# Moving five stages of a Mamba block's hand-written order by up to one state

## The chip, the cores and the metric

The kernel runs on one core of a Trainium2 chip. The metric is the device time in microseconds (us): the median of three runs of the kernel before, 1044.56 (1044.49 to 1044.77). Beside it stands one profiled execution, from which all durations are read.

The engines are TensorE (PE; PEld is its weight load), VectorE (DVE), ScalarE (ACT) and GpSimd (POOL); SyncE (SP) issues the transfers. Each runs its own list of instructions in order, and they meet through semaphores.

## What is computed

The input is x of 16 sequences x 512 positions x 128 channels in float32. A Mamba layer with its own residual is wrapped in two normalizations, then follows a gated feed-forward with another residual:

```python
h  = layernorm(layernorm(x), gamma, beta)
xz = h @ in_proj_w.T;  xin, z = split(xz)            # 256 channels each
xc = silu(causal_depthwise_conv(xin, 4 taps) + conv_b)
dt, B, C = split(xc @ x_proj_w.T, [8, 16])           # 8, 16 and 16 wide
dt = softplus(dt @ dt_proj_w.T + dt_proj_b)
# for each of 16 states s and each channel:
#   h_s[l] = exp(dt[l] * A_s) * h_s[l-1] + dt[l] * xc[l] * B_s[l]
y  = sum_s h_s * C_s + xc * D
a  = layernorm(x) + (y * silu(z)) @ out_proj_w.T
x1 = x + layernorm(a)
f  = layernorm(x1);  g = previous position of f
r  = sigmoid((mu_r*f + (1-mu_r)*g) @ W_r.T)
k  = square(relu((mu_k*f + (1-mu_k)*g) @ W_k.T))
out = x1 + layernorm(f_ffn),  f_ffn = r * (k @ W_v.T)
```

## The kernel before

A unit is one of the 16 sequences. Its 256 inner channels lie as two halves of 128 partitions, its 512 positions along the free dimension. The recurrence runs state by state, so there are 16 x 16 = 256 steps t; step t is state t mod 16 of unit t // 16. In the text "state 4" is every step with t mod 16 = 4. Each step passes through four engines:

- ScalarE makes the decay factors `da` = exp(dt * A_s) in PSUM, one half at a time (line 518). There is one `da` buffer for each half, so the next is made only after the scan that reads it.
- VectorE makes `dbu` = dt * xc * B_s two steps ahead (line 590), except in states 0, 3, 6, 8 and 12, whose `dbu` GpSimd makes four steps ahead (line 318). Then it scans both halves, `h` (line 662).
- GpSimd multiplies by C_s, `prod` (line 312).
- TensorE adds `prod` into `y_acc` with an identity matrix, three steps behind (line 715). Ahead of state 0's sum it writes the skip term xc * D there (line 711), which waits until VectorE has read the unit before out of `y_acc` and gated it (`yg`, line 601).

All other work of a unit is spread over neighbouring steps by a table. `AT` gives each stage an offset and a slot: the stage of unit u stands at step 16 u + offset. `POINT_AT` does the same for the points at which the four normalizations' statistics are turned into scales. `MOVED` gives single stages of the first two units another place. An engine's loop goes through the steps and issues at each slot what the table has there. On ScalarE slot 0 lies between the two `da` of a step and slot 1 behind the second. On VectorE slot 0 lies ahead of the step's `dbu` and scans, slot 1 between the scans, slot 2 behind them. On TensorE slot 0 lies ahead of the step's sum and slot 1 behind it. A stage that stands early in the list waits at the head of its engine, with everything behind it.

The stages that the text speaks of: `xproj` (TensorE, line 733) projects xc to dt, B and C of a later unit; `low` (ScalarE, line 363) copies that out of PSUM; `bc_store` writes it to memory, from where the rows of B and C come back, two states at a time, broadcast to all partitions (`bc`, line 284). `dt0` and `dt1` (line 750) and `soft` (ScalarE, two softplus between two table loads, lines 404 to 408) make dt. `hn` (line 389) normalizes the input, `ht` turns it to `hT` for the convolution (line 773). `silu` and `tanh` share one block between two table loads (lines 485 to 503). `outproj` (line 758) is the projection of `yg`, `take_v` (VectorE, line 609, four instructions) adds the residual to it and frees its PSUM bank, `bn_attn` makes its statistics, `log_var` and `rstd` (ScalarE) the scale r, `shift` (GpSimd, line 304) the product of mean and r, and `x1_scale` (ScalarE, line 389, x<-v,shift,r) applies both. `key`, `gate` and `value` (line 741) belong to the feed-forward, `take_o` (line 623) takes their product.

These matrix products share two PSUM banks, `misc`: the list of all fills in table order alternates between them, and each waits until the fill two before it in that list has been emptied.

Of the kernel before, what the change touches and what calls it, by code (L numbers as in the profile page):

```python
# [46 lines left out]

    "dtu": (-6, 0), "x1_add": (30, 0), "out_add": (71, 0),

    "hn": (-26, 0), "ht": (-22, 0), "conv_out0": (-19, 0), "conv_out1": (-17, 0), "z_out0": (-16, 0),  # L50
    "z_out1": (-15, 0), "silu": (-14, 1), "low": (-12, 0), "soft": (-9, 0), "dtu_copy": (-2, 1),
    "x1_scale": (27, 0), "f_scale": (44, 1), "ft": (47, 1), "key_out": (49, 0), "key_sq": (49, 1),
    "tanh": (50, 1), "o_scale": (69, 0),

    "bn_front": (-46, 1), "bn_mid": (34, 1), "gate_y": (18, 2), "take_o": (52, 0), "bn_out": (52, 2),
    "take_v": (21, 2), "bn_attn": (23, 1),

    "value": (51, 0), "xproj": (-13, 1), "outproj": (20, 0), "dt0": (-11, 0), "dt1": (-10, 0), "front_tr": (-23, 0),
    "conv0": (-21, 0), "conv1": (-19, 0), "back_tr": (46, 1), "key": (48, 0), "z0": (-17, 1), "z1": (-16, 1),
    "gate": (49, 1),  # L60
}

POINT_AT = {"log_var": (-39, 0), "rstd": (-39, 1), "shift": (-39, 0)}

MOVED = {
    ("front_tr", 0): (-25, 0), ("ht", 0): (-24, 0), ("conv0", 0): (-23, 0), ("conv1", 0): (-21, 0),
# [12 lines left out]
PLACED = {}  # L79
for stages, count in ((AT, UNITS), (POINT_AT, POINTS)):  # L80
    for name, (offset, slot) in stages.items():
# [18 lines left out]
def unit_at(name, t, slot=0):  # L100
    return PLACED.get((name, t, slot))


def pool_makes_at(t):
    made = t + POOL_AHEAD
    return [made] if 0 <= made < STEPS and by_pool(made) else []


def by_pool(t):
    return t > 0 and t % S in POOL_STATES  # L110


def pool_made(t):
    return sum(by_pool(i) for i in range(t + 1))
# [6 lines left out]
def wait(engine, semaphore, value):  # L121
    if value > 0:
        engine.wait_ge(semaphore, value)


def mamba_sandwich(nc, x, ln_gamma, ln_beta, in_proj_w, conv_w, conv_b, x_proj_w, dt_proj_w,
# [6 lines left out]
    with ctx:  # L133
        def sb(name, shape, dt=FP32):
            return ctx.enter_context(nc.sbuf_tensor(name, shape, dt))

        def sem(name):
            return ctx.enter_context(nc.semaphore(name))
# [35 lines left out]
        hn = sb("hn", [P, TILES, P])  # L174
        hT = sb("hT", [P, L])
        xz = sb("xz", [P, XZ_RING, 2, HALVES, L])
        low = sb("low", [P, L])
# [21 lines left out]
        shift = sb("shift", [P, STAT_RING, 16])  # L199
# [18 lines left out]
        bn_front, bn_attn, bn_mid, bn_out = sem("bn_front"), sem("bn_attn"), sem("bn_mid"), sem("bn_out")  # L218
# [9 lines left out]
        def x_ready(engine, u):  # L228
            engine.wait_ge(x_in[u % X_RING], 16 * (u // X_RING + 1))

        def bc_ready(engine, t):
            g = t // PER_GROUP
            engine.wait_ge(bc_in[g % BC_RING], 16 * (g // BC_RING + 1))

        def dt_ready(engine, u):
            for half in range(HALVES):
                engine.wait_ge(drained[bank_of(f"dt{half}", u)], count_of(f"dt{half}", u))

        def b_row(t):
            return bc[:, t // PER_GROUP % BC_RING, 0, t % PER_GROUP].unsqueeze(1).to_broadcast([P, HALVES, L])  # L240

        def c_row(t):
            return bc[:, t // PER_GROUP % BC_RING, 1, t % PER_GROUP].unsqueeze(1).to_broadcast([P, HALVES, L])
# [51 lines left out]
        @block.gpsimd  # L295
        def _(pool):
            nc.gpsimd.memset(ident[:], 0.0).then_inc(ident_made, 1)
            pool.wait_ge(ident_made, 1)
            nc.gpsimd.affine_select(out=ident[:], in_=ident[:], compare_op=ALU.not_equal, fill=1.0,
                                    base=0, pattern=[[-1, P]], channel_multiplier=1).then_inc(ident_made, 1)  # L300

            def shift_of(p):
                pool.wait_ge(rstd_made, p + 1)
                nc.gpsimd.tensor_tensor(shift[:, p % STAT_RING], neg_mean[:], r[:, p % STAT_RING, 0:16],  # L304
                                        ALU.mult).then_inc(shift_made, 1)

            for t in range(FIRST, LAST):
                if 0 <= t < STEPS:
                    pool.wait_ge(scanned, 2 * t + 2)
                    bc_ready(pool, t)  # L310
                    wait(pool, y_added, t + 1 - PROD_RING)
                    nc.gpsimd.tensor_tensor(prod[:, t % PROD_RING], h[:, t % H_RING], c_row(t),  # L312
                                            ALU.mult).then_inc(prod_made, 1)
                for made in pool_makes_at(t):
                    bc_ready(pool, made)
                    pool.wait_ge(dtu_made, made // S + 1)
                    wait(pool, scanned, 2 * (made + 1 - DBU_RING))
                    nc.gpsimd.tensor_tensor(dbu[:, made % DBU_RING], dtu[:], b_row(made),  # L318
                                            ALU.mult).then_inc(dbu_pool, 1)
                p = unit_at("shift", t)  # L320
                if p is not None:
                    shift_of(p)
                u = unit_at("dtu", t)
                if u is not None and u > 0:
                    dt_ready(pool, u)
                    pool.wait_ge(silu_made, u + 1)
                    wait(pool, dtu_copied, u)
                    wait(pool, dbu_pool, pool_made(S * u - 1))
                    nc.gpsimd.tensor_tensor(dtu[:], dt[:, u % 2], xz[:, u % XZ_RING, 0],  # L329
                                            ALU.mult).then_inc(dtu_made, 1)  # L330
                u = unit_at("x1_add", t)
                if u is not None:
                    pool.wait_ge(x1_scaled, u + 1)
                    x_ready(pool, u)
                    nc.gpsimd.tensor_tensor(x1[:, u % X1_RING], x1[:, u % X1_RING], xr[:, u % X_RING],
                                            ALU.add).then_inc(x1_made, 1)
                u = unit_at("out_add", t)
                if u is not None:
                    pool.wait_ge(o_scaled, u + 1)
                    nc.gpsimd.tensor_tensor(o[:, u % 2], o[:, u % 2], x1[:, u % X1_RING],  # L340
                                            ALU.add).then_inc(out_made, 1)
# [497 lines left out]
```

## Time and profile before

| what | value |
|---|---|
| median of the runs | 1044.56 us |
| profiled execution, its own time | 1042.27 us |
| its span, first to last instruction | 1040.5 us |
| mean granted TensorE clock | 0.957 of full speed |
| VectorE busy | 874.8 us, 948 instructions |
| GpSimd busy | 857.7 us, 410 instructions |
| TensorE busy | 837.4 us, 2387 instructions |
| ScalarE busy | 700.6 us, 1174 instructions |

Busy time is the sum of the instructions' durations; rows of one engine overlap a little, so start distances are somewhat shorter than durations. The rows further down are from the list of waits (who waited for whom, summed), from timelines (instructions in order of time, equal neighbours merged, with the idle time of the engine ahead of them in brackets) and from tables by stretch.

### The profile page before, as it was taken

How to read it: one execution, taken by the hardware profiler on the slowest of the kernel's cores; microseconds unless marked ns; L12 is line 12 of the kernel's file. 1: busy time of each engine (PE TensorE's matmuls, PEld its weight loads, DVE VectorE, ACT ScalarE, POOL GpSimd, SP SyncE). 2: the span in 40 equal slices, each digit the busy share in tenths (PEclk: the TensorE clock that was granted, in tenths of full speed). 3: DMA queues.
4: the chain of work that ended last, by engine and by line, in shares of the span. 5: the costliest groups of instructions: out<-in, count | busy, mean ns of one | idle time of the engine just before them, and what ended most of it. 6: DMA issues, size and time to landing. Idle time of an engine off the chain costs nothing.

```text
span 1040.5 us, 9074 instructions
## 1 busy us (share of the span) xinstructions
PE 837.4 (80%) x2387; PEld 399.0 (38%) x2387; DVE 874.8 (84%) x948; ACT 700.6 (67%) x1174; POOL 857.7 (82%) x410
## 2 busy tenths in 40 slices
PE   6678886887888888787988978798888879867663
PEld 3233433343433434343443434344343434333241
DVE  4599898898989988898989889898988999899821
ACT  5666666676867766676776677676667768665555
POOL 0399798898979898897979889797988989899811
PEclk9899998999999999999999999999999999999877
DMA  2635343444435445344443535353443444445100
GB/s 66 215 124 172 123 161 135 147 156 142 160 129 162 156 140 174 127 168 143 160 137 131 175 131 173 134 170 126 139 158 132 162 134 161 139 157 162 50 11 31
DMA packets 55893, 144.91 MB, mean 139 GB/s; under 512 B 5114, under 2 KB 22562, under 8 KB 55842
## 3 DMA queue, kind: packets, MB, share of 16 engines
q1 hardware_dynamic: 54466, 144.30, 41.7%
q8 instruction: 19, 0.31, 0.1%
q14 instruction: 32, 0.26, 0.1%
q10 hardware_dynamic: 1376, 0.03, 0.1%
HBM read 139.08 MB, written 5.24 MB: 139 GB/s over the span
## 4 chain that ended last, share of the span: by engine, by line
DVE 27%; PE 27%; issue 18%; ACT 14%; POOL 11%; DMA 1%; POOLq 0%; DVEq 0%; SPq 0%; ACTq 0%
DVE h L662 17%; PE y_acc L715 10%; POOL prod L312 8%; DVE dbu L590 5%; ACT da L518 5%; PE y_acc L711 3%; PE misc L773 3%; PE misc L733 2%; DVE bn L538 2%; PE misc L795 2%; ACT x L389 2%; PE misc L788 2%; POOL dbu L318 2%; DVE yg L601 2%; PE misc L789 1%
## 5 line engine op out<-in xcount | busy, mean ns | idle before, releaser
L312 POOL TENSOR_TENSOR prod<-h,bc 128x1024 f32<-128x1024 f32 x256 | 601.6, 2361 | 103.4 <-DVE h L662 102.0
L662 DVE TENSOR_TENSOR_SCAN h<-da,dbu 128x512 f32<-128x512 f32 x512 | 598.2, 1205 | 97.1 <-ACT da L518 96.0
L715 PE MATMUL y_acc<-prod,ident 128*128 128x512 f32 x1024 | 493.4, 611 | 45.5 <-POOL prod L312 45.4
L518 ACT ACTIVATE da<-dt,neg_a 128x512 f32<-128x512 f32 x512 | 346.7, 685 | 208.1 <-DVE h L662 207.7
L715 PEld LDWEIGHTS y_acc<-prod,ident 128*128 128x128 f32 x1024 | 193.4, 196 | 285.1 <-issue 208.3
L590 DVE TENSOR_TENSOR dbu<-dtu_ps,bc 128x1024 f32<-128x1024 f32 x174 | 208.5, 1199 | 0.0
L318 POOL TENSOR_TENSOR dbu<-dtu,bc 128x1024 f32<-128x1024 f32 x79 | 187.6, 2375 | 3.5 <-DMA bc<-bc_scratch 3.5
L773 PE MATMUL misc<-hT,tap_wT 128*128 128x512 f32 (+3 forms) x256 | 123.7, 601 | 36.5 <-ACT hT L363 36.5
L773 PEld LDWEIGHTS misc<-hT,tap_wT 128*128 128x128 f32 x256 | 48.4, 194 | 104.4 <-issue 55.5
L711 PE MATMUL y_acc<-xz,diag_d 128*128 128x512 f32 x64 | 40.2, 762 | 42.7 <-DVE yg L601 42.7
L750 PE MATMUL misc<-low,dt_wT 128*128 128x512 f32 x64 | 33.5, 610 | 22.6 <-DVE v L609 21.9
L340 POOL TENSOR_TENSOR o<-o,x 128x512 f32<-128x512 f32 x16 | 20.3, 1268 | 36.0 <-ACT o L389 36.0
L389 ACT ACTIVATE x<-v,shift,r 128x128 f32<-128x128 f32 x64 | 26.4, 482 | 34.7 <-POOL shift L304 34.7
L363 ACT ACTIVATE low<-misc 128x512 f32<-128x512 f32 x16 | 9.5, 596 | 50.7 <-PE misc L733 50.7
L733 PE MATMUL misc<-xz,xp_wT 128*128 128x512 f32 x64 | 32.1, 625 | 10.8 <-ACT xz L493 10.0
L795 PE MATMUL misc<-hT,z_wT 128*128 128x512 f32 x64 | 33.8, 612 | 7.7 <-ACT xz L363 7.7
L329 POOL TENSOR_TENSOR dtu<-dt,xz 128x1024 f32<-128x1024 f32 x15 | 35.4, 2363 | 0.0
L711 PEld LDWEIGHTS y_acc<-xz,diag_d 128*128 128x128 f32 x64 | 13.0, 222 | 56.8 <-issue 56.8
L758 PEld LDWEIGHTS misc<-out_wT,yg 128*128 128x128 f32 x256 | 31.0, 192 | 7.8 <-issue 7.2
L304 POOL TENSOR_TENSOR shift<-neg_mean,r 128x16 f32<-128x16 f32 x22 | 5.0, 229 | 34.4 <-ACT r L384 34.4
L758 PE MATMUL misc<-out_wT,yg 128*128 128x128 f32 x256 | 31.3, 275 | 0.4 <-DVE yg L601 0.4
L623 DVE SCALAR_TENSOR_TENSOR o<-gate,misc 128x512 f32<-128x512 f32 x16 | 10.6, 664 | 22.5 <-ACT gate L501 13.8
(90 smaller groups left out, 734.6 us busy)
## 6 DMA issues: line engine op xcount, KB each, us to landing
bc<-bc_scratch SPq DMA_DIRECT2D x128, 1024.0 KB, 5.3
xr<-in_L_attn_x SPq DMA_DIRECT2D x16, 256.0 KB, 3.2
out<-o SPq DMA_DIRECT2D x16, 256.0 KB, 5.1
bc_scratch<-low SPq DMA_DIRECT2D x16, 64.0 KB, 4.0
h<-in_L_attn_in_proj_w SPq DMA_DIRECT2D x1, 256.0 KB, 3.7
h<-in_L_attn_out_proj_w SPq DMA_DIRECT2D x1, 128.0 KB
h<-in_L_ffn_W_r SPq DMA_DIRECT2D x1, 64.0 KB
h<-in_L_ffn_W_k SPq DMA_DIRECT2D x1, 64.0 KB
```

The costliest lines, as they stand in the source:

```text
L312: nc.gpsimd.tensor_tensor(prod[:, t % PROD_RING], h[:, t % H_RING], c_row(t), ALU.mult).then_inc(prod_made, 1)
L318: nc.gpsimd.tensor_tensor(dbu[:, made % DBU_RING], dtu[:], b_row(made), ALU.mult).then_inc(dbu_pool, 1)
L389: last = nc.scalar.activation(dst[:, j, :], src[:, j, :], ACT.Identity, bias=shift[:, p % STAT_RING, col + j:col + j + 1], scale=r[:, p % ...
L518: nc.scalar.activation(da[:, half], dt[:, u % 2, half], ACT.Exp, scale=neg_a[:, half, s:s + 1]).then_inc(da_made, 1)
L590: nc.vector.tensor_tensor(dbu[:, t % DBU_RING], dtu[:] if t < FROM_SBUF else dtu_ps[:], b_row(t), ALU.mult).then_inc(dbu_dve, 1)
L662: nc.vector.tensor_tensor_scan(h[:, t % H_RING, half], da[:, half], dbu[:, t % DBU_RING, half], 0.0, ALU.mult, ALU.add).then_inc(scanned, 1)
L711: nc.tensor.matmul(y_acc[:, half], diag_d[:, half], xz[:, u % XZ_RING, 0, half], start=True, stop=False)
L715: last = nc.tensor.matmul(y_acc[:, half], ident[:], prod[:, t % PROD_RING, half], start=False, stop=(s == S - 1))
L733: last = nc.tensor.matmul(dst[:], xp_wT[:, half], xz[:, u % XZ_RING, 0, half], start=(half == 0), stop=(half == HALVES - 1))
L758: last = nc.tensor.matmul(dst[:, j * P:(j + 1) * P], yg[:, half, j * P:(j + 1) * P], out_wT[:, half, :], start=(half == 0), stop=(half == ...
L773: last = nc.tensor.matmul(misc[bank_of(g, u)][:, back_by:L], tap_wT[:, half, TAPS - 1 - back_by], hT[:, 0:L - back_by], start=(back_by == ...
L795: nc.tensor.matmul(dst[:], z_wT[:, half], hT[:], start=True, stop=True).then_inc(filled[bank_of(f"z{half}", u)], 1)
```

## The change

Seven entries of the tables change, and one block of GpSimd's loop moves.

- `xproj` goes from behind state 0's skip term and sum to ahead of them; `value` goes from the head of one step to the tail of the step before, so that the order of the fills stays.
- `soft` goes from between the two `da` of state 7 to behind the second.
- `ht` goes from between the two `da` of state 10 to behind state 9's second; `log_var` and `rstd` go half a step up on ScalarE, `shift` one step up on GpSimd and there ahead of the step's `dbu`.
- `take_v` goes from behind state 5's scans to ahead of that step's `dbu` and scans.

```diff
-    "hn": (-26, 0), "ht": (-22, 0), "conv_out0": (-19, 0), "conv_out1": (-17, 0), "z_out0": (-16, 0),
-    "z_out1": (-15, 0), "silu": (-14, 1), "low": (-12, 0), "soft": (-9, 0), "dtu_copy": (-2, 1),
+    "hn": (-26, 0), "ht": (-23, 1), "conv_out0": (-19, 0), "conv_out1": (-17, 0), "z_out0": (-16, 0),
+    "z_out1": (-15, 0), "silu": (-14, 1), "low": (-12, 0), "soft": (-9, 1), "dtu_copy": (-2, 1),
...
-    "take_v": (21, 2), "bn_attn": (23, 1),
+    "take_v": (21, 0), "bn_attn": (23, 1),
...
-    "value": (51, 0), "xproj": (-13, 1), "outproj": (20, 0), "dt0": (-11, 0), "dt1": (-10, 0), "front_tr": (-23, 0),
+    "value": (50, 1), "xproj": (-13, 0), "outproj": (20, 0), "dt0": (-11, 0), "dt1": (-10, 0), "front_tr": (-23, 0),
...
-POINT_AT = {"log_var": (-39, 0), "rstd": (-39, 1), "shift": (-39, 0)}
+POINT_AT = {"log_var": (-40, 1), "rstd": (-39, 0), "shift": (-40, 0)}
...
+                p = unit_at("shift", t)
+                if p is not None:
+                    shift_of(p)
                 for made in pool_makes_at(t):
...
-                p = unit_at("shift", t)
-                if p is not None:
-                    shift_of(p)
```

What this does to the order is seen at three places. First TensorE around states 15 and 0, before: the skip term reads `diag_d`, `xproj` reads `xp_wT`, the sums read `prod`.

```order
L715 MATMUL y_acc<-prod,ident 128x512 x2
L741 MATMUL misc<-mix_wT,key 128x128 x4
L711 MATMUL y_acc<-xz,diag_d 128x512 x2
L715 MATMUL y_acc<-prod,ident 128x512 x2
L733 MATMUL misc<-xz,xp_wT 128x512 x2
L758 MATMUL misc<-out_wT,yg 128x128 x8
```

The same place with the change:

```order
L715 MATMUL y_acc<-prod,ident 128x512 x2
L741 MATMUL misc<-mix_wT,key 128x128 x4
L733 MATMUL misc<-xz,xp_wT 128x512 x2
L711 MATMUL y_acc<-xz,diag_d 128x512 x2
L715 MATMUL y_acc<-prod,ident 128x512 x2
L758 MATMUL misc<-out_wT,yg 128x128 x8
```

The two products of `xproj` pass the two of the skip term and the two of the first sum; `value` (L741) stands where it stood.

Second VectorE from state 3's `dbu` work to state 6, before: L609 is `take_v`, the four scans of one row are those of two states.

```order
L590 TENSOR_TENSOR dbu<-dtu_ps,bc 128x1024
L662 SCALAR_TENSOR_TENSOR h<-da,dbu 128x512 x4
L590 TENSOR_TENSOR dbu<-dtu_ps,bc 128x1024
L662 SCALAR_TENSOR_TENSOR h<-da,dbu 128x512 x2
L609 SCALAR_TENSOR_TENSOR v<-xr,r,misc 128x128 x4
L662 SCALAR_TENSOR_TENSOR h<-da,dbu 128x512 x2
```

With the change:

```order
L590 TENSOR_TENSOR dbu<-dtu_ps,bc 128x1024
L662 SCALAR_TENSOR_TENSOR h<-da,dbu 128x512 x4
L609 SCALAR_TENSOR_TENSOR v<-xr,r,misc 128x128 x4
L590 TENSOR_TENSOR dbu<-dtu_ps,bc 128x1024
L662 SCALAR_TENSOR_TENSOR h<-da,dbu 128x512 x4
```

`take_v` now stands behind state 4, and the scans of states 5 and 6 follow one another with nothing between them.

Third GpSimd from state 5 to state 10, before: L304 is `shift`, the single `dbu` row is that of state 12, L329 makes dt * xc.

```order
L312 TENSOR_TENSOR prod<-h,bc 128x1024 x4
L318 TENSOR_TENSOR dbu<-dtu,bc 128x1024
L312 TENSOR_TENSOR prod<-h,bc 128x1024
L304 TENSOR_TENSOR shift<-neg_mean,r 128x16
L312 TENSOR_TENSOR prod<-h,bc 128x1024
L329 TENSOR_TENSOR dtu<-dt,xz 128x1024
```

With the change (the line of `dbu` is 321 there):

```order
L312 TENSOR_TENSOR prod<-h,bc 128x1024 x4
L304 TENSOR_TENSOR shift<-neg_mean,r 128x16
L321 TENSOR_TENSOR dbu<-dtu,bc 128x1024
L312 TENSOR_TENSOR prod<-h,bc 128x1024 x2
L329 TENSOR_TENSOR dtu<-dt,xz 128x1024
```

`shift` passes one `dbu` and one `prod` of 128x1024.

## Rows read from the trace of the kernel before

**Rows 1.** Page, busy us (share of the span) x instructions of each engine.

```profile
PE 837.4 (80%) x2387; PEld 399.0 (38%) x2387; DVE 874.8 (84%) x948; ACT 700.6 (67%) x1174; POOL 857.7 (82%) x410
```

**Rows 2.** Waits: engine, line, waited for whom: us in total, times, longest.

```profile
DVE h L662 <- ACT da L518: 96.0, 52, 4.8
ACT low L363 <- PE misc L733: 50.7, 14, 5.1
ACT x L389 <- POOL shift L304: 34.7, 16, 2.3
```

**Rows 3.** Timeline, VectorE: start, length, instruction, count, [idle before, who ended it].

```profile
139.98 1.22 DVE L662 TENSOR_TENSOR_SCAN h<-da,dbu 128x512 f32<-128x512 f32 x1 [1.77 <-ACT da L518]
...
472.14 1.22 DVE L662 TENSOR_TENSOR_SCAN h<-da,dbu 128x512 f32<-128x512 f32 x1 [1.78 <-ACT da L518]
...
533.01 1.22 DVE L662 TENSOR_TENSOR_SCAN h<-da,dbu 128x512 f32<-128x512 f32 x1 [3.48 <-ACT da L518]
545.74 1.22 DVE L662 TENSOR_TENSOR_SCAN h<-da,dbu 128x512 f32<-128x512 f32 x1 [1.33 <-ACT da L518]
560.10 1.22 DVE L662 TENSOR_TENSOR_SCAN h<-da,dbu 128x512 f32<-128x512 f32 x1 [1.94 <-ACT da L518]
593.80 1.22 DVE L662 TENSOR_TENSOR_SCAN h<-da,dbu 128x512 f32<-128x512 f32 x1 [3.48 <-ACT da L518]
...
973.44 1.22 DVE L662 TENSOR_TENSOR_SCAN h<-da,dbu 128x512 f32<-128x512 f32 x1 [1.94 <-ACT da L518]
```

**Rows 4.** Timeline, TensorE around state 0 of one unit: skip, xproj, outproj.

```profile
524.59 3.39 PE L711 MATMUL y_acc<-xz,diag_d 128*128 128x512 f32 x4 [2.33 <-DVE yg L601]
...
529.80 1.88 PE L733 MATMUL misc<-xz,xp_wT 128*128 128x512 f32 x4
531.51 1.95 PE L758 MATMUL misc<-out_wT,yg 128*128 128x128 f32 x16
```

**Rows 5.** Timeline, ScalarE in the same stretch: tanh and low.

```profile
522.48 0.58 ACT L501 ACTIVATE gate<-misc 128x512 f32<-128x512 f32 x1
...
531.79 0.60 ACT L363 ACTIVATE low<-misc 128x512 f32<-128x512 f32 x1 [4.36 <-PE misc L733]
```

**Rows 6.** Stretches: us, PE busy (x), granted clock, DMA share, GB/s.

```profile
526.00:528.00 2.00, 2.00 (x4) 0.50 0.87 305
...
462.00:470.00 8.00, 5.41 (x19) 1.00 0.41 141
```

**Rows 7.** Timeline, VectorE and ScalarE, states 4 to 6: take_o, hn, take_v.

```profile
527.73 0.67 DVE L623 SCALAR_TENSOR_TENSOR o<-gate,misc 128x512 f32<-128x512 f32 x1
...
537.80 1.63 ACT L389 ACTIVATE hn<-xr,shift,r 128x128 f32<-128x128 f32 x4
538.17 1.10 DVE L609 SCALAR_TENSOR_TENSOR v<-xr,r,misc 128x128 f32<-128x128 f32 x4
...
539.19 2.33 DVE L662 TENSOR_TENSOR_SCAN h<-da,dbu 128x512 f32<-128x512 f32 x2
```

**Rows 8.** Timeline, ScalarE, state 7: first table load, first da behind the block.

```profile
541.15 1.28 ACT L404 ACT_TABLE_LOAD   x1
...
545.02 1.30 ACT L518 ACTIVATE da<-dt,neg_a 128x512 f32<-128x512 f32 x2
```

**Rows 9.** Timeline, GpSimd and ScalarE, state 11: shift and x.

```profile
557.50 0.22 POOL L304 TENSOR_TENSOR shift<-neg_mean,r 128x16 f32<-128x16 f32 x1
...
557.84 1.65 ACT L389 ACTIVATE x<-v,shift,r 128x128 f32<-128x128 f32 x4 [2.31 <-POOL shift L304]
```

**Rows 10.** Tile bc, 300 to 700 us: GpSimd products, and landing of the loads.

```profile
L312 POOL TENSOR_TENSOR prod<-h,bc x108: 2339/2362/2390, 299.0 to 699.8; 128x1024 f32<-128x1024 f32 x108
...
DMA to landing us min/median/max: 5.0/5.3/7.0
```

**Rows 11.** Timeline, start-up: dbu on VectorE and on GpSimd side by side.

```profile
36.85 1.23 DVE L590 TENSOR_TENSOR dbu<-dtu,bc 128x1024 f32<-128x1024 f32 x1 [0.21 <-DMA bc<-bc_scratch]
36.90 3.38 POOL L318 TENSOR_TENSOR dbu<-dtu,bc 128x1024 f32<-128x1024 f32 x1 [3.50 <-DMA bc<-bc_scratch]
```

## The prediction

> **What bounds the kernel now.** First the busy line [rows 1]: VectorE 84%, GpSimd 82% and TensorE 80% are close together, so no engine's sum is the time, and the question is who waits. The list of waits [rows 2] answers it. VectorE waited 96.0 us in 52 places, all for ScalarE's decay factors (da); ScalarE in turn waited 50.7 us for TensorE's B/C projection and 34.7 us for GpSimd's shift. The timeline of VectorE [rows 3] says where. In a full unit it idles three times: 3.48 us at 533.01 (state 4), 1.33 at 545.74 (state 7), 1.94 at 560.10 (state 11). The next unit's first wait stands at 593.80, so a unit is 60.79 us, and VectorE works through 60.79 - 6.75 = 54.04 of it. The first kind stands 14 times (units 1 to 14 of the loop) and varies, 3.48 or, as at 472.14, 1.78; the second 14 times at 1.33, together 18.6; the third 15 times, the first 1.77 and the last 1.94 [rows 3], three at 1.76 and twelve at 1.95, together 28.6. Nine others (start-up, and four under 0.3 us) make 9.3. So the first kind has 96.0 - 9.3 - 18.6 - 28.6 = 39.5, and the three together 86.7 us. These are the waits that the change touches.
>
> How such a wait arises: da of one half can be made only when the scan that read it before is done, so whatever ScalarE does between two da must fit into what VectorE still has: about one scan, plus any other VectorE work at that point. I call that work the cover.
>
> **The change part by part.**
>
> *B/C projection (xproj) ahead of the skip term.* Now TensorE stands still 2.33 us until VectorE has made yg, does the skip term (524.59), the sum of state 0, and only then xproj (529.80) [rows 4]; ScalarE waits 4.36 us with low [rows 5] and VectorE 3.48. In the new order xproj needs silu and, for its bank, the tanh that ends at 522.48 + 0.58 = 523.06 [rows 5]. With 1.88 us [rows 4] it ends near 525.0. ScalarE wants it at 531.79 - 4.36 = 527.43, so 2.4 us are to spare and the wait goes, whatever its size in a unit: **-39.5 us**. VectorE lost 0.88 less than ScalarE waited, so low itself fits. The skip term starts at 525.0 instead of 524.59; this is hidden, since the next to read y is yg a unit later. Bounds: 0 (xproj still late) to 39.5; I take the upper end, for the spare is larger than xproj itself.
>
> The clock at this place: between 526 and 528 us the granted clock was 0.50, the 1.2 GHz level, after the 2.33 us standstill, and the skip term took 3.39 us; between 462 and 470 it was 1.00, 2.4 GHz, and the wait of low's scan was 1.78 instead of 3.48 [rows 3, 4, 6]. The Trainium skill, "TensorE: Matmul & The Clock Gate", Part 1, says that the array's clock is halved unless activity releases it. By that rule the filled standstill keeps the clock at full level here. If it drops all the same, the first rival below gives the price from rows.
>
> *Value* changes its slot but not its place among TensorE's instructions (still between the sum of state 15 and what follows): 0, and it keeps xproj's bank the same.
>
> *v two scans earlier.* Cost of the move itself: none, four instructions are only reordered. But VectorE now reaches v at state 5's head. Its outproj comes after skip and sum (1.72 each at full clock, as from xproj's start to outproj's, so until 528.4) and after take_o, which frees the bank at 527.73 + 0.67 = 528.4 [rows 7], so it ends at 528.4 + 1.95 = 530.3 [rows 4]. VectorE, without the wait, does the two scans of state 4 (2.3) and 0.7 of statistics behind take_o, and is at v at about 531.2: 0.9 to spare, 0. What is late next is hn. It runs 537.80 to 539.43 on ScalarE between the two da of state 6, the second da takes 0.67 more and is ready at 540.1 [rows 7]; VectorE needs it at the second scan of the pair from 539.19, that is 540.3. Only v (538.17 to 539.19) makes that fit by 0.2. With v gone from there the scan wants da at 539.3: a **new wait of 0.8 us** in each unit that has both, units 1 to 13: **+10.4**. Bounds 0 to 13 x 1.02 = 13.3. TensorE's second dt product, whose bank v frees, loses its wait; VectorE does not see it: 0.
>
> *Softplus between two states.* The block (table load, two softplus, table load) lasts 545.02 - 541.15 = 3.87 us [rows 8]. In its old place, between the halves of state 7, the cover misses by 1.33. In the new place ScalarE needs, from the end of state 6's second scan, 0.72 + 3.87 + 0.69 + 0.1 = 5.4 us until state 8's first da; VectorE has dbu 9, two scans, statistics of v and dbu 10, four starts 1.12 apart (the scan pair of 2.33 in [rows 7] is 1.2 + 1.12) and 0.7: 5.2. A wait of 0.2 stays: 14 x (1.33 - 0.2) = **-15.8 us**. Bounds -18.6 to 0.
>
> *r, shift and hT up a state.* The shift ran at 557.50, behind the product of state 9 and the dbu of state 12; ScalarE, waiting 2.31 us, started x at 557.84 [rows 9]. Ahead of these two, of some 2.3 us each, it comes 4.6 us earlier, and the wait goes. VectorE lost 1.94 of ScalarE's 2.31, so x itself then fits with 0.37 to spare: **-28.6 us**. On GpSimd the shift holds the dbu behind it only if r is late: r is made after state 9's first da, one da and 0.2 us after state 8's first scan, while GpSimd still has 1.1 us of scan and 2.36 us of product before it. 0. hT half a state earlier shortens TensorE's wait ahead of the convolution, which nobody waits for; 0 to both sides.
>
> *The sum*: -39.5 + 10.4 - 15.8 - 28.6 = **-73.5 us**. The unit becomes 54.04 + 0.8 + 0.2 = 55.0 us.
>
> *What could not keep up.* GpSimd has 22 instructions of 2.36 [rows 10] and some 2.7 us of small ones per unit, at most 54.6 and less because starts overlap by 0.05: it follows at 55.0, nearly without idling. The closest transfer is the load of the B and C rows of states 4 and 5: it is issued after GpSimd's product of state 13, lands in 5.3 us (5.0 to 7.0) [rows 10], and VectorE's dbu 4 needs it. From the end of state 8's scans GpSimd takes 9 x 2.32 + 0.2 = 21.1 us to there, VectorE 24 starts of 1.12 = 26.9 to dbu 4: 26.9 - 21.1 - 5.3 - 0.1 = 0.4 to spare, 0 taken, up to 1.3 at the slowest landing.
>
> The profiled execution took 1042.27 us (its span is 1040.5), 2.29 below the median 1044.56. 1042.27 - 73.5 = 968.8; set against the median, **971.1 us**. 0.2%, 2.1 us, is about what a measurement of this kernel can tell from no change.
>
> **The rivals.**
>
> *One new wait per unit* (0.14): v waits for outproj (at half clock skip takes 3.39 instead of 1.72, and outproj comes 0.8 after its spare is used up) or dbu 4 for its rows (up to 1.3). About 14 x 1.0 = 14: **985 us**. For it: both spares are under 1 us. Against: the standstill that went ahead of half clock shrinks to 0.9.
>
> *Low goes on waiting* (0.05): xproj stands still behind silu, tanh or its bank as long as it did behind skip. Then the change doesn't do its main part, and -15.8 - 28.6 + 10.4 = -34 stays: **1010 us**. Against: the 2.4 us to spare.
>
> *The idle time only moves to GpSimd's side* (0.03): its products come so late that ring depths hold VectorE back at the old pace: **1044 us**. It would need 59 us of work per unit; the rows show at most 54.6.
>
> *GpSimd is blocked* (0.03), slower than before. At start-up a GpSimd dbu took 3.38 us, 1.02 more than usual, while a VectorE dbu read dtu and bc, both in SBUF [rows 11]. If VectorE's scans blocked GpSimd in the same way, filling VectorE's idle time would lengthen GpSimd's unit by 1.02 per blocked instruction; from 54 us it passes the old mean of about 60 with six blocked ones per unit, and with eight the unit is 62: 14 x 2 later, **1073 us**. Against: with VectorE busy beside them, 108 products stayed within 2339 to 2390 ns [rows 10]. The Trainium skill, "SBUF — State Buffer", Who interferes with whom, has the rule: a VectorE instruction with two SBUF inputs and a GpSimd instruction that reads SBUF exclude each other. Scans and later dbu take one input from PSUM, so by it nothing is added, and the trace agrees: 3.38 at start-up, 2.36 after.
>
> *All idle time goes* (0.03), hn and softplus included: 1044.56 - 86.7 = **958 us**.
>
> **How the numbers follow.** 0.72 is left for the forecast, with its own range 961 to 979 (the hn and softplus terms at their bounds, and half of the first rival's wait). The range reaches from 958 to 990, over the best case and the first rival. Faster by over 0.2%: 0.72 + 0.14 + 0.05 + 0.03 = 0.94; within it 0.03; slower 0.03.
>
> **What would show it.** Right: low's and x's waits gone from the list of waits; VectorE's wait for da near 96.0 - 73.5 = 22 us; idle of 0.8 ahead of state 6's second scan; xproj ahead of skip without a long standstill. Wrong: VectorE waiting for outproj at v, or for the rows at dbu; GpSimd products above 2.4 us; a unit far from 55 us.

## The result and the profile after

The changed kernel runs in 969.61 us, the median of 4 runs (967.38 to 969.94), against 1044.53 us of the kernel before on the same chip. The ratio is 0.9278, with a 95% interval of 0.9262 to 0.9294. The prediction said 971.1. The profiled execution took 969.94 us (span 968.1), 72.3 less than the one before.

The busy line of the page, against [rows 1]:

```profile
PE 829.2 (86%) x2387; PEld 388.8 (40%) x2387; DVE 873.5 (90%) x948; ACT 702.9 (73%) x1174; POOL 856.5 (88%) x410
```

The instructions are as many as before, so work was neither added nor taken away. All engines' shares have risen because the span is shorter. The list of waits (us in total, times, longest), against [rows 2]:

```profile
DVE h L662 <- ACT da L518: 21.1, 33, 4.3
...
PE misc L773 <- ACT hT L363: 10.1, 14, 0.8
```

VectorE's wait for da has gone from 96.0 to 21.1, by 74.9 us; that is the whole gain of 72.3 us, and 2.6 us more. ScalarE's wait of 50.7 for the projection is no longer in the list, and of its 34.7 for the shift 0.4 is left. TensorE's wait for hT at the convolution is 10.1; in the kernel before it was

```profile
PE misc L773 <- ACT hT L363: 36.5, 14, 2.6
```

The prediction called that saving worthless, which the experiments below deny. The timeline of VectorE in two units, against [rows 3]:

```profile
502.92 1.22 DVE L662 TENSOR_TENSOR_SCAN h<-da,dbu 128x512 f32<-128x512 f32 x1 [0.67 <-ACT da L518]
...
509.58 2.34 DVE L662 TENSOR_TENSOR_SCAN h<-da,dbu 128x512 f32<-128x512 f32 x2 [0.30 <-ACT da L518]
...
557.85 1.22 DVE L662 TENSOR_TENSOR_SCAN h<-da,dbu 128x512 f32<-128x512 f32 x1 [0.67 <-ACT da L518]
```

A unit now lasts 557.85 - 502.92 = 54.93 us, 60.79 before, and holds two idles: 0.67 in state 6, the new wait behind hn (predicted 0.8), and 0.30 at state 8, what is left of the softplus (predicted 0.2). The idles in states 4 and 11 are gone. TensorE's timeline shows why the first went, against [rows 4]:

```profile
488.64 1.96 PE L733 MATMUL misc<-xz,xp_wT 128*128 128x512 f32 x4 [1.15 <-ACT gate L501]
490.43 1.88 PE L711 MATMUL y_acc<-xz,diag_d 128*128 128x512 f32 x4
492.15 1.88 PE L715 MATMUL y_acc<-prod,ident 128*128 128x512 f32 x4
493.98 2.02 PE L758 MATMUL misc<-out_wT,yg 128*128 128x128 f32 x16
...
513.39 1.12 PE L773 MATMUL misc<-hT,tap_wT 128*128 128x512 f32 x2 [0.77 <-ACT hT L363]
```

The projection now stands still 1.15 us for the tanh, and behind it the skip term starts without a gap and takes 1.88, not 3.39. ScalarE, against [rows 5, 7, 9]: low and x have no idle ahead of them, and hn lies where it lay, between the two da of state 6.

```profile
492.80 0.58 ACT L363 ACTIVATE low<-misc 128x512 f32<-128x512 f32 x1
...
500.68 1.63 ACT L389 ACTIVATE hn<-xr,shift,r 128x128 f32<-128x128 f32 x4
...
517.06 1.64 ACT L389 ACTIVATE x<-v,shift,r 128x128 f32<-128x128 f32 x4
```

Over a stretch of 300 us (busy us of PE, PEld, DVE, ACT, POOL with counts, then the granted clock, the DMA share and GB/s) the clock is at its upper level throughout, against the falls of [rows 6]:

```profile
400.00:700.00 300.00, 273.52 (x794) 127.78 (x795) 294.67 (x308) 232.08 (x391) 293.30 (x138) 1.00 0.49 163
```

GpSimd's products (min/median/max ns) are as long as in [rows 10], while VectorE is busy 98% of the stretch above (294.67 of 300):

```profile
L312 POOL TENSOR_TENSOR prod<-h,bc x117: 2331/2362/2402, 299.4 to 697.8; 128x1024 f32<-128x1024 f32 x117
```

### The profile page after: what moved, and what is told of

The parts are those of the page before. It is cut to its first block, busy times and chain, and to the rows that moved or that the text cites. A ratio compares the mean times of both kernels' runs of the same rounds, so it can differ in the third digit from the quotient of the medians.

```text
span 968.1 us, 9074 instructions
## 1 busy us (share of the span) xinstructions
PE 829.2 (86%) x2387; PEld 388.8 (40%) x2387; DVE 873.5 (90%) x948; ACT 702.9 (73%) x1174; POOL 856.5 (88%) x410
## 4 chain that ended last, share of the span: by engine, by line
DVE 37%; issue 23%; ACT 17%; POOL 12%; PE 8%; DMA 1%; DVEq 0%; POOLq 0%; SPq 0%; ACTq 0%
DVE h L662 25%; DVE dbu L590 8%; POOL prod L312 8%; ACT da L518 3%; ACT hn L389 2%; PE y_acc L715 2%; ACT L404 2%; ACT dt L363 2%; POOL dbu L321 2%; DVE v L609 2%; POOL dtu L329 1%; PE misc L773 1%; DVE bn L538 1%; ACT L408 1%; ACT xz L493 1%
## 5 line engine op out<-in xcount | busy, mean ns | idle before, releaser
L662 DVE TENSOR_TENSOR_SCAN h<-da,dbu 128x512 f32<-128x512 f32 x512 | 595.4, 1206 | 22.6 <-ACT da L518 21.1
L715 PEld LDWEIGHTS y_acc<-prod,ident 128*128 128x128 f32 x1024 | 184.2, 191 | 306.2 <-issue 169.4
L773 PE MATMUL misc<-hT,tap_wT 128*128 128x512 f32 (+3 forms) x256 | 124.1, 603 | 10.1 <-ACT hT L363 10.1
L733 PE MATMUL misc<-xz,xp_wT 128*128 128x512 f32 x64 | 34.7, 668 | 29.4 <-ACT xz L493 14.7
L340 POOL TENSOR_TENSOR o<-o,x 128x512 f32<-128x512 f32 x16 | 20.3, 1268 | 35.8 <-ACT o L389 35.8
L304 POOL TENSOR_TENSOR shift<-neg_mean,r 128x16 f32<-128x16 f32 x22 | 5.0, 226 | 35.9 <-ACT r L384 35.9
L329 POOL TENSOR_TENSOR dtu<-dt,xz 128x1024 f32<-128x1024 f32 x15 | 35.4, 2358 | 0.0
L711 PE MATMUL y_acc<-xz,diag_d 128*128 128x512 f32 x64 | 32.8, 637 | 2.3 <-DVE yg L601 2.3
L758 PEld LDWEIGHTS misc<-out_wT,yg 128*128 128x128 f32 x256 | 30.2, 192 | 10.4 <-issue 9.8
L623 DVE SCALAR_TENSOR_TENSOR o<-gate,misc 128x512 f32<-128x512 f32 x16 | 10.7, 667 | 22.3 <-ACT gate L501 13.8
L733 PEld LDWEIGHTS misc<-xz,xp_wT 128*128 128x128 f32 x64 | 11.8, 206 | 42.8 <-ACT xz L493 33.0
L493 ACT ACTIVATE xz<-xz 128x2048 f32<-128x2048 f32 x15 | 28.7, 1910 | 0.2
L363 ACT ACTIVATE xz<-misc,conv_bias 128x512 f32<-128x512 f32 x32 | 21.4, 670 | 7.6 <-PE misc L773 7.6
```

The costliest lines, as they stand in the source:

```text
L363: nc.scalar.activation(out_, misc[b][:], func, **kw).then_inc(drained[b], 1)
L493: nc.scalar.activation(xz[:, silu % XZ_RING], xz[:, silu % XZ_RING], ACT.Silu).then_inc(silu_made, 1)
L662: nc.vector.tensor_tensor_scan(h[:, t % H_RING, half], da[:, half], dbu[:, t % DBU_RING, half], 0.0, ALU.mult, ALU.add).then_inc(scanned, 1)
L715: last = nc.tensor.matmul(y_acc[:, half], ident[:], prod[:, t % PROD_RING, half], start=False, stop=(s == S - 1))
L733: last = nc.tensor.matmul(dst[:], xp_wT[:, half], xz[:, u % XZ_RING, 0, half], start=(half == 0), stop=(half == HALVES - 1))
L758: last = nc.tensor.matmul(dst[:, j * P:(j + 1) * P], yg[:, half, j * P:(j + 1) * P], out_wT[:, half, :], start=(half == 0), stop=(half == ...
```

## The experiments

The first theory was the prediction's: each of three waits is a price of its own, v costs one, and hT and value cost nothing. The rivals were that the parts depend on each other through TensorE, that hT is worth something, and that GpSimd could be blocked. The kernels ran on three chips. On the first (projection, softplus, shift or v put back) the kernel before took 1042.14 us, and a cost is set against 0.9278 x 1042.14 = 966.9 us. On the second (hT put back, the added cover, two operands in SBUF) it took 1044.06 us, and the changed kernel ran there itself. On the third (hT late with more room, the two parts moved alone, the control) it took 1042.14 us again; runs of different chips are compared by their ratios.

**The changed kernel again**, with no edit, beside the runs that follow on the second chip.

> The changed kernel unchanged, for comparison on the same chip: ratio to the kernel before 0.928 (0.926 to 0.929).

969.94 us, ratio 0.9285 [0.9272, 0.9298]: the result stands.

**The projection put back behind the skip term.**

```diff
-    "value": (50, 1), "xproj": (-13, 0),
+    "value": (51, 0), "xproj": (-13, 1),
```

> The changed kernel (969.6 us) with xproj and value back in their old places. Theory of the walk: low waits for xproj again behind skip and sum. In the changed kernel's rows skip would start at 489.95, xproj would end near 495.2 at full clock, low would start 2.4 us late and VectorE would lose 0.9 less, 1.5 us, in each of 14 units; at half clock, which the returned standstill brings back in some units, 1.7 more. So +21 to +45 us, and +39.5 (1009) if the mix is that of the kernel before. Rival, the other moved stages already hide xproj: +0 to +8 us.

1012.04 us, ratio 0.9714 [0.9692, 0.9737]: +45.1. Both waits are back in the list of waits, and in the timeline of VectorE and of TensorE:

```profile
DVE h L662 <- ACT da L518: 63.5, 47, 4.3
...
ACT low L363 <- PE misc L733: 53.2, 14, 4.4
```

```profile
520.81 1.22 DVE L662 TENSOR_TENSOR_SCAN h<-da,dbu 128x512 f32<-128x512 f32 x1 [3.48 <-ACT da L518]
```

```profile
512.39 3.63 PE L711 MATMUL y_acc<-xz,diag_d 128*128 128x512 f32 x4 [2.53 <-DVE yg L601]
515.82 1.94 PE L715 MATMUL y_acc<-prod,ident 128*128 128x512 f32 x4
517.60 1.88 PE L733 MATMUL misc<-xz,xp_wT 128*128 128x512 f32 x4
```

The standstill of 2.53 us and the slow skip behind it (3.63 us; the clock is 0.57 from 512 to 516) are those of [rows 4]. VectorE's wait of 3.48 or 1.78 is that of [rows 3]; the 14 of them make 42.1 us, 39.5 in the kernel before, as the short wait, that of the units in which the clock did not fall, stands in two units here and in four there.

**The projection moved alone**, the same edit the other way round in the kernel before.

> The kernel before with the B/C projection (and value's slot) alone moved. The prediction's step as it stands: -39.5 us, about 1005, with ScalarE's wait for TensorE ahead of low gone. If late hT costs something as soon as VectorE loses this wait (chain theory), the waits of about 0.5 us in state 1 appear in some units: up to 14 x 0.53 = 7 us less gain, about 1012. If the clock still falls in units, low waits in them and the gain is under 30 us, above 1014.

1001.22 us, ratio 0.9607 [0.9592, 0.9621]: -40.9, where the step said -39.5. In the list of waits VectorE's for da falls from 96.0 to 57.1, by 38.9, and low's for TensorE is gone. In the kernel before this part is worth what its waits add up to. The late hT costs little here: TensorE still waits 35.8 us for it, and of the waits in state 1 that the expectation allowed for, VectorE has four, of 0.16 to 0.36 us.

```profile
DVE h L662 <- ACT da L518: 57.1, 40, 4.3
```

**The softplus back between the halves of state 7.**

```diff
-"soft": (-9, 1)
+"soft": (-9, 0)
```

> The changed kernel with softplus back between the two da of state 7. Walk: the wait of 1.33 us returns in place of 0.30, 14 x 1.03 = +14.4 us, 984. Rival, GpSimd was already the limit (it idles only 1.3 us a unit) and VectorE's wait is free: +0 to +4 us.

979.3 us, ratio 0.9403 [0.9372, 0.9434]: +12.4. VectorE waits 1.07 in state 7, not 1.33, so less was to be lost here than in the kernel before:

```profile
513.92 1.22 DVE L662 TENSOR_TENSOR_SCAN h<-da,dbu 128x512 f32<-128x512 f32 x1 [1.07 <-ACT da L518]
```

**r and shift back to their old slots, the shift behind product and dbu** (three of the tables' entries, of which eight change in all).

```diff
-POINT_AT = {"log_var": (-40, 1), "rstd": (-39, 0), "shift": (-40, 0)}
+POINT_AT = {"log_var": (-39, 0), "rstd": (-39, 1), "shift": (-39, 0)}
...
-                p = unit_at("shift", t)
-                if p is not None:
-                    shift_of(p)
                 for made in pool_makes_at(t):
...
+                p = unit_at("shift", t)
+                if p is not None:
+                    shift_of(p)
```

> The changed kernel with log_var, rstd and shift back a state later, and shift behind the dbu in its step. Walk: shift comes one dbu and one product (4.6 us) later, at 518.9 instead of 514.3 of the changed kernel's timeline, x wants it at 517.06, so ScalarE waits 2.1 and VectorE 1.7 us in 15 places: +25 us (24 to 29), 995. Rival, the earlier low alone had given x its shift in time: +0 to +6 us.

995.89 us, ratio 0.9567 [0.955, 0.9583]: +29.0. The list of waits and VectorE's timeline:

```profile
ACT x L389 <- POOL shift L304: 32.8, 16, 2.3
```

```profile
532.86 1.22 DVE L662 TENSOR_TENSOR_SCAN h<-da,dbu 128x512 f32<-128x512 f32 x1 [1.78 <-ACT da L518]
```

**v back two scans later.**

```diff
-"take_v": (21, 0)
+"take_v": (21, 2)
```

> The changed kernel with v back behind state 5's scans. Walk: VectorE's wait for hn's da (0.67 us, 13 units) goes, -8.7 us, 961; the dt1 product then waits for v until about 502, still before softplus at 506. Rival, v early is needed so that dt1 and softplus come in time: +5 us or more.

956.15 us, ratio 0.9182 [0.9164, 0.92]: 10.7 us faster than the change. The wait behind hn is gone from the timeline, and VectorE's wait for da in the list of waits is 12.5, 8.6 less. Its wait for the output projection at v is 0.8 in one place, where the changed kernel has 3.2 in three, 2.4 more. What the late v costs is short: TensorE waits 11.7 us for it in 13 places, and in two places dbu 4 waits for its rows, by 0.21 and 0.18.

```profile
501.76 2.34 DVE L662 TENSOR_TENSOR_SCAN h<-da,dbu 128x512 f32<-128x512 f32 x2 [0.30 <-ACT da L518]
...
531.35 1.23 DVE L590 TENSOR_TENSOR dbu<-dtu_ps,bc 128x1024 f32<-128x1024 f32 x1 [0.18 <-DMA bc<-bc_scratch]
```

**hT back behind the first da of state 10.**

```diff
-"ht": (-23, 1)
+"ht": (-22, 0)
```

> The changed kernel with hT back between the two da of state 10. Walk: hT waits for nobody there, and nobody on VectorE's path waits for it: 0 (within 2 us of the changed kernel on the same chip), with TensorE's wait for hT back up from 10 us to some 36. Rival, the convolution is late without it: +5 us or more.

987.57 us, ratio 0.9463 [0.9447, 0.9478]: **+17.6 where 0 was expected.** The list of waits gives VectorE 20 us more, in 21 more places:

```profile
PE misc L773 <- ACT hT L363: 41.7, 14, 3.0
DVE h L662 <- ACT da L518: 41.3, 54, 4.3
...
ACT xz L363 <- PE misc L795: 14.9, 20, 1.2
```

The last line is ScalarE waiting for the products of z (z0 and z1, line 795). The changed kernel has no such wait. The kernel before has one of 0.7 us, and there TensorE waits at these products for ScalarE:

```profile
PE misc L795 <- ACT xz L363: 7.7, 10, 0.8
```

The chain can be read from three timelines of one unit at full clock, TensorE's, ScalarE's and VectorE's:

```profile
471.86 1.12 PE L773 MATMUL misc<-hT,tap_wT 128*128 128x512 f32 x2 [3.01 <-ACT hT L363]
...
492.12 1.02 PE L795 MATMUL misc<-hT,z_wT 128*128 128x512 f32 x2
```

```profile
493.18 0.60 ACT L363 ACTIVATE xz<-misc 128x512 f32<-128x512 f32 x1 [0.30 <-PE misc L795]
```

```profile
494.40 1.22 DVE L662 TENSOR_TENSOR_SCAN h<-da,dbu 128x512 f32<-128x512 f32 x1 [0.53 <-ACT da L518]
...
544.29 1.22 DVE L662 TENSOR_TENSOR_SCAN h<-da,dbu 128x512 f32<-128x512 f32 x1 [0.65 <-ACT da L518]
...
551.44 1.22 DVE L662 TENSOR_TENSOR_SCAN h<-da,dbu 128x512 f32<-128x512 f32 x1 [1.46 <-ACT da L518]
```

The convolution starts 3.01 us after TensorE was free, TensorE is still behind when it reaches z1, ScalarE waits for z1 with an evacuation that stands ahead of a da, and VectorE waits 0.53 for that da. In the next unit the clock fell behind the same standstill, and the waits are 0.65 and 1.46. Windows of the two units, from the standstill on:

```profile
470.00:474.00 4.00, 2.14 (x5) 1.06 (x6) 4.00 (x5) 3.32 (x6) 4.00 (x4) 1.00 0.57 178
...
526.00:530.00 4.00, 2.79 (x4) 1.15 (x5) 4.00 (x4) 3.74 (x8) 4.00 (x3) 0.75 0.39 129
```

Over the loop there are 5 waits of about 0.53, 6 pairs of about 0.65 and 1.46, and 5 waits of 0.63 to 1.46 in the first and the last unit concerned: 2.6 + 12.7 + 5.1 = 20.4, which is the 20 us. The pairs stand in the units in which the clock fell behind the standstill, the single waits in those in which it stayed at 1.00.

**hT late, with more room for ScalarE behind the convolution.** This tests the chain.

```diff
-"ht": (-23, 1), "conv_out1": (-17, 0), "z_out0": (-16, 0), "z_out1": (-15, 0)
+"ht": (-22, 0), "conv_out1": (-17, 1), "z_out0": (-16, 1), "z_out1": (-15, 1)
```

> hT goes back behind the first da of state 10, as in undo_ht, but the three evacuations that follow the convolution (conv_out1, z_out0, z_out1) come half a state later on ScalarE. Chain theory (late hT starts the convolution 3 us late, TensorE then runs without a gap up to z1, and ScalarE waits at these three evacuations ahead of a da that VectorE needs at once): the waits of 0.53 us in state 1 go, at most 0.2 to 0.5 us stays per unit, so between as changed and 977 us. Rival (hT's own 0.6 us between two da of state 10 has no cover): VectorE goes on waiting, near 987 us as in undo_ht.

977.86 us, ratio 0.9383 [0.9367, 0.94], or 0.0080 x 1042 = 8.3 us less than with hT late alone. VectorE's wait for da is 25.2, near the 21.3 of the changed kernel on the second chip: although TensorE waits for hT as long as before (41.6 us), and the clock fell behind each of the 13 standstills of 2.9 to 3.0 us, from 129 to 800 us, 16 of the 20 us of VectorE's waiting are gone. ScalarE still waits for the products of z as long as with hT late alone (15.0 us), but the evacuation that waits now stands behind the step's second da and not ahead of it:

```profile
ACT xz L363 <- PE misc L795: 15.0, 24, 0.8
```

VectorE's timeline and the windows of such a unit show nothing left of the waits of state 1 and after, although the clock falls to 0.76:

```profile
560.55 1.22 DVE L662 TENSOR_TENSOR_SCAN h<-da,dbu 128x512 f32<-128x512 f32 x1 [0.67 <-ACT da L518]
567.22 2.34 DVE L662 TENSOR_TENSOR_SCAN h<-da,dbu 128x512 f32<-128x512 f32 x2 [0.30 <-ACT da L518]
...
601.38 1.22 DVE L601 TENSOR_TENSOR yg<-y_acc,xz 128x1024 f32<-128x1024 f32 x1 [0.24 <-PE y_acc L715]
```

```profile
567.00:571.00 4.00, 1.98 (x4) 0.68 (x4) 3.78 (x4) 2.94 (x9) 3.82 (x3) 1.00 0.41 124
571.00:575.00 4.00, 1.73 (x2) 0.84 (x3) 4.00 (x4) 2.91 (x5) 4.00 (x4) 0.76 0.64 204
```

So the chain by the evacuations carried the larger part of VectorE's wait for da. Of the time, 8.3 of the 17.6 us came back, and the kernel is 0.9 us above its expected band of up to 977: the late TensorE now shows at yg, whose sum comes 0.24 us late in ten units and 0.56 and 0.91 in two more, and in four units at other da (0.65, 0.21 and 0.28). That hT itself has no cover in its old place is ruled out, for its place is the old one here, and in neither kernel does VectorE wait in state 10.

**hT moved alone**, in the kernel before.

> The kernel before with hT alone moved up half a state. Chain theory: in the kernel before VectorE has no wait in states 15 to 1, where the late convolution strikes, so there is nothing to gain: 0, within 2 us of the kernel before, though TensorE's wait for hT (36.5 us in 14) shrinks to some 10. Rival (hT's old place has no cover): about -17, 1027 us.

1044.35 us, ratio 1.0021 [1.0009, 1.0033]: no gain, but a loss of some 2 us. TensorE's wait for hT shrinks all the same, and VectorE's stays at its 96:

```profile
DVE h L662 <- ACT da L518: 95.7, 49, 5.1
...
PE misc L773 <- ACT hT L363: 7.7, 14, 0.6
```

In the kernel before the step of 0 was right; in the changed kernel it was wrong.

**v back, and the statistics of the output (bn_out) moved to state 7 as cover for the softplus.**

```diff
-"bn_out": (52, 2), "take_v": (21, 0)
+"bn_out": (55, 0), "take_v": (21, 2)
```

> The changed kernel with v back behind state 5's scans and the statistics of o moved from behind state 4's scans to the head of state 7, into the stretch that covers softplus. Walk: hn's wait (0.67 us, 13 units) and softplus's 0.30 (14 units) both go, 13 us less than the changed kernel, 4 less than with v back alone; a unit is 53.9 us. Rival, GpSimd (53.7 us of work a unit) or the load ahead of state 4's dbu takes over and the second step gives 0 to 1 us: then waits of dbu for its rows or of scans for GpSimd's dbu show.

952.37 us (951.74 to 953.07), ratio 0.9121 [0.9109, 0.9134]: 17.6 less than the change where 13 was expected, and the fastest here. VectorE does not idle at all between 400 and 700 us. The list of waits explains 15.2 of the 17.6, 12.2 at da (21.3 in the changed kernel beside it) and 3.0 at v (4.6 there):

```profile
DVE h L662 <- ACT da L518: 9.1, 9, 4.3
...
DVE v L609 <- PE misc L758: 1.6, 1, 1.6
```

VectorE's busy time is 2.6 us shorter as well (871.0, against 873.6 of the changed kernel beside it). Why it is, was not followed.

**VectorE's dbu from SBUF, not from its PSUM copy**, with two dtu buffers so that nothing else has to wait: the price of the rival in which GpSimd is blocked.

```diff
-nc.vector.tensor_tensor(dbu[:, t % DBU_RING], dtu[:] if t < FROM_SBUF else dtu_ps[:], b_row(t),
+nc.vector.tensor_tensor(dbu[:, t % DBU_RING], dtu[:, t // S % 2], b_row(t),
...
-dtu = sb("dtu", [P, HALVES, L])
+dtu = sb("dtu", [P, 2, HALVES, L])
...
+                    wait(pool, dbu_dve, dve_made(S * (u - 1) - 1))
```

> The changed kernel with two buffers for dtu, and VectorE's dbu (11 a unit) reading dtu in SBUF instead of its copy in PSUM, so with both inputs in SBUF, as at start-up. If such an instruction blocks GpSimd's by 1.02 us, as the start-up row shows, GpSimd's unit becomes 53.7 + 11.2 = 65 us against 54.9: about +140 us, 1110, with products of some 3.4 us. If the start-up row had another cause (a late load): 0 to +5 us and products at 2.36.

1132.9 us, ratio 1.0845 [1.0823, 1.0867]: 163 slower than the change. The instructions of each engine, by tile (ns min/median/max), and a lengthened dbu in each timeline, first GpSimd's, then VectorE's:

```profile
L312 POOL TENSOR_TENSOR prod<-h,bc x256: 2331/2367/3426, 41.6 to 1080.2; 128x1024 f32<-128x1024 f32 x128
L591 DVE TENSOR_TENSOR dbu<-dtu,bc x177: 1189/1244/3455, 35.5 to 1068.7; 128x1024 f32<-128x1024 f32 x177
```

```profile
500.22 3.35 POOL L321 TENSOR_TENSOR dbu<-dtu,bc 128x1024 f32<-128x1024 f32 x1
```

```profile
505.96 3.30 DVE L591 TENSOR_TENSOR dbu<-dtu,bc 128x1024 f32<-128x1024 f32 x1
```

**Its control:** the same buffers and the same added wait, with dbu from the PSUM copy.

```diff
-dtu[:, t // S % 2], b_row(t),
+dtu[:, t // S % 2] if t < FROM_SBUF else dtu_ps[:], b_row(t),
```

> The control of two_sbuf: the same two dtu buffers and the same added wait on GpSimd, but VectorE's dbu goes on reading the copy in PSUM. If the +163 us of two_sbuf come from two SBUF inputs on VectorE, this runs as the changed kernel, 970 within 3 us, with GpSimd's products at 2.36 us; if from the added buffer or wait, near 1130 us.

968.16 us, ratio 0.9292 [0.9277, 0.9308], as the change. So the 163 us come from where the operand lies:

```profile
L312 POOL TENSOR_TENSOR prod<-h,bc x256: 2333/2360/2436, 41.0 to 916.3; 128x1024 f32<-128x1024 f32 x128
L591 DVE TENSOR_TENSOR dbu<-dtu_ps,bc x174: 1195/1197/1225, 44.3 to 907.0; 128x1024 f32<-128x1024 f32 x174
```

## Why the prediction was right, and where it was not

- **What bounds the kernel** (VectorE's waits for da, in three kinds): right. The gain is the fall of that one wait, by 74.9 us: the three kinds held 86.7, of which 4.2 is left at the softplus, and 8.6 behind hn is new.
- **The projection, -39.5:** right by itself (-40.9 alone, with 38.9 us less waiting). Undone in the changed kernel it costs 45.1; 2.6 of these 5.6 us more are the longer waits in two more units at the lower clock, the rest was not followed. The spare of 2.4 us was enough. The step had the projection wait for the tanh, and that is what TensorE's 1.15 us of standstill names.
- **The clock:** the skip term went from 3.39 to 1.88 us, and with the projection put back 3.63 returned. The Trainium skill, "TensorE: Matmul & The Clock Gate", Part 1, has activity release the array's clock; the trace agrees in that the falls of [rows 6] went with the standstills. Yet a standstill is no sure sign of a fall: behind the same 3.01 us the clock stayed at 1.00 in one unit of the kernel with hT late and went to 0.75 over 4 us in the next.
- **v, +10.4:** right in sign and size; the undone move gains 10.7. The wait behind hn is 0.67, predicted 0.8, and stands 13 times in the changed kernel (once at 0.45), 8.6 us together, which is what VectorE's waiting for da lost with v put back. A further 2.4 us are v's own waits for the output projection, which the step had put at 0.
- **The softplus, -15.8:** right in kind, too large in size. 0.30 stays where 0.2 was said, and the old place, in the new order, costs 1.07, not 1.33. Undone it gives 12.4. In the sum the softplus came out 1.4 us short (14.4 by its waits) and hn's wait 1.8 us small (8.6), and the two misses nearly cancel.
- **The shift, -28.6:** right; undone it gives 29.0.
- **hT, 0: the step that failed**, in its words "shortens TensorE's wait ahead of the convolution, which nobody waits for; 0 to both sides". It holds in the kernel before (1.0021) and not in the changed one (+17.6 undone). The wait ahead of the convolution delays everything behind it on TensorE, up to z1. There ScalarE had room in the kernel before, as TensorE waited for it (7.7 us in 10 places), and has none with hT put back, as it waits for TensorE (14.9 us in 20 places). That the room went with VectorE's idle time, which the other parts removed, is argued: the projection's part alone did not use it up, and the other parts did not run alone. The step looked for a reader of the convolution in the old timeline, where the spare was still there, and gave no price if it were gone.
- **Why the sum held all the same:** it was made of the waits that the old trace shows, and an early hT only kept a new one from arising. Had the change left hT where it was, the same sum would have said 971 for a kernel that takes 987.57, inside the range of 958 to 990 but for a reason not in it. That the change moved hT too, which the forecast priced at 0, was luck for its number. The narrower range of 961 to 979 does not follow from what it names: with both terms at their bounds the sum gives 958 and 990.
- **The rivals:** the first, one new wait per unit for v or for the rows, did not come: v waits for the output projection in two units more than before, and dbu 4 nowhere in the loop. Low does not wait, and GpSimd follows at 54.93 us per unit. In these runs GpSimd is blocked only where VectorE reads two operands from SBUF. The Trainium skill, "SBUF — State Buffer", Who interferes with whom, has that rule: such an instruction contends with a GpSimd instruction that reads SBUF, and one with at most one SBUF input, outside the 2-port modes, does not. With both operands in SBUF the trace agrees (3.43 us for a product of 2.36), and so does the control with the PSUM copy (2.44 at most).

## What to carry to other kernels

When a change removes several waits of the same engine, a spare read from the old trace can shrink with them. So price a side step twice: in the old timeline, and with the idle time that the other steps remove taken out of it. An operation without a waiting reader is free only as long as its reader's reader has room. And cover is placed like work: v's 1.1 us on VectorE was worth 10.7 us beside hn, and some 0.7 us of statistics beside the softplus took its remaining wait away.

## What the runs showed of the hardware

- The blocking between VectorE and GpSimd goes both ways, and is at most of the size of the other engine's instruction: with two operands in SBUF, VectorE's dbu of 1.2 us took up to 3.46 us, and GpSimd's product of 2.36 up to 3.43. Only GpSimd's side had stood in the trace of before [rows 11].
- In the loop of the changed kernel the clock fell at 104 us, behind a standstill of TensorE of 3.08 us, stayed at 1.00 from 108 to 848 us with standstills of up to 1.85 us (0.8 ahead of the convolution, 1.15 ahead of the projection in most units), and fell again at 848 us, behind one of 2.82 us. The same kernel on the second chip stood still for the same 2.82 us at that place and the clock stayed at 1.00. With a standstill of 3.0 us ahead of the convolution it fell in 8 of 13 units of the kernel with hT put back, and in all 13 of the one with more room for ScalarE.
